# Two convolution stages of a five-stage kernel written out image by image, with neighbouring images interleaved

## The diff under test

Both loops over the images are written out. In the norm stage there are two padded images, and TensorE's order becomes: products of image b, transposes of b + 1, sum of the quarters of b; VectorE normalises b + 1 and makes the positions of b - 1 in image b's turn. In the second offset stage there are two pairs of banks for partial products; TensorE does the products of image b and then the sum of b - 1, the positions follow two images behind, and loads are no longer queued behind the positions of the image just before. The split of the second layer's weights now stands between the offsets of the last image but one and those of the last. `offsets_act` is cut in two, `quarters_act` being its first part.

```diff
@@ -222,12 +222,16 @@
     return mm
 
 
-def offsets_act(act, b, psA, psB, quarters, scale, bias, offs, msk, k):
+def quarters_act(act, b, psA, quarters, k):
 
     act.wait_ge(k.s_conv, since(b + 1))
     act.wait_ge(k.s_sum, since(2 * b))
     for h in range(2):
         act.activation(quarters[:, h, :], psA[:, h, 0:HALF], ACT.Copy).then_inc(k.s_quarters, 1)
+
+
+def offsets_act(act, b, psB, scale, bias, offs, msk, k):
+
     act.wait_ge(k.s_pos, since(2 * b))
     act.wait_ge(k.s_reach, since(b))
     for h in range(2):
@@ -247,7 +251,7 @@
         dve.wait_ge(k.s_offs, since(2 * b + h + 1))
         dve.tensor_tensor(pos[:, h, :], offs[:, h, :], p0n[:, h * HALF:(h + 1) * HALF],
                           ALU.add).then_inc(k.s_pos, 1)
-    dve.tensor_reduce(reach[0:OFF, bass.ds(b, 1)], offs[:], AX.XY, ALU.max,
+    dve.tensor_reduce(reach[0:OFF, b:b + 1], offs[:], AX.XY, ALU.max,
                       apply_absolute_value=True).then_inc(k.s_reach, 1)
 
 
@@ -448,10 +452,9 @@
 
         xs = sb("x", [128, CT, B, PIX])
         xn = sb("xn", [128, CT, PIX])
-        xp = sb("xp", [128, CT, 2, PADW, PADW], F16)
+        xp = sb("xp", [128, 2, CT, 2, PADW, PADW], F16)
         xt = sb("xt", [BP, NB, 2, C], F16)
         gn = gn_buffers(sb)
-        cur = sb("cur", [128, 2 * CT])
         wo32 = sb("wo32", [128, CT * TAPS, OFF])
         wo = sb("wo", [128, 2, CT * TAPS, 32], F16)
         maxes, most = sb("maxes", [128, W_SLOTS + 1]), sb("most", [128, 1])
...
@@ -487,11 +490,13 @@
                 sp.dma_start(xs[:, :, b, :], x[b].rearrange("(k p) i j -> p k (i j)", p=128)
                              ).then_inc(s_img[b], 16)
             wts.load(sp, w1, k)
-            with sp.Fori(0, B) as b:
-                sp.wait_ge(k.s_xthi, since(len(TWOS) * (b + 1)))
-                sp.wait_ge(k.s_xtlo, since(len(TWOS) * (b + 1)))
-                sp.dma_start(xT_d[b], xt[:].rearrange("p t h c -> p (t h c)")).then_inc(k.s_xtout, 16)
-                store_positions_sp(sp, b, pos_d[b], pos, msk, k, by_row=True)
+            for b in range(B + 1):
+                if b < B:
+                    sp.wait_ge(k.s_xthi, since(len(TWOS) * (b + 1)))
+                    sp.wait_ge(k.s_xtlo, since(len(TWOS) * (b + 1)))
+                    sp.dma_start(xT_d[b], xt[:].rearrange("p t h c -> p (t h c)")).then_inc(k.s_xtout, 16)
+                if b:
+                    store_positions_sp(sp, b - 1, pos_d[b - 1], pos, msk, k, by_row=True)
             sp.wait_ge(k.s_xtout, since(16 * B))
             sp.wait_ge(k.s_posout, since(32 * B))
 
@@ -510,29 +515,35 @@
             offset_weights_dve(dve, wo32, wo, maxes2, most2, osc, kept, k, "p1", "m1")
             gn_statistics_dve(dve, s_img, lambda ct, b: xs[:, ct, b, :], gn, k)
             dve.wait_ge(k.s_zero, since(3))
-            with dve.Fori(0, B) as b:
-                dve.tensor_copy(cur[:], gn.cols[:, bass.ds(b, 1), :].rearrange("p b c -> p (b c)")
-                                ).then_inc(k.s_cur, 1)
-                dve.wait_ge(k.s_cur, since(b + 1))
-                dve.wait_ge(k.s_tr, since(len(TWOS) * b))
-                dve.wait_ge(k.s_xphi, since(CT * b))
+
+            def normalised(b):
+                if b:
+                    dve.wait_ge(k.s_tr, since(len(TWOS) * b))
+                    dve.wait_ge(k.s_xphi, since(CT * b))
+                    dve.wait_ge(k.s_xplo, since(CT * b))
                 for ct in range(CT):
-                    img = xs[:, ct, bass.ds(b, 1), :].rearrange("p b q -> p (b q)")
-                    dve.tensor_scalar(xn[:, ct, :], img, cur[:, ct:ct + 1],
-                                      cur[:, CT + ct:CT + ct + 1], ALU.subtract, ALU.mult
+                    dve.tensor_scalar(xn[:, ct, :], xs[:, ct, b, :], gn.cols[:, b, ct:ct + 1],
+                                      gn.cols[:, b, CT + ct:CT + ct + 1], ALU.subtract, ALU.mult
                                       ).then_inc(k.s_xn, 1)
+
+            normalised(0)
+            for b in range(B):
                 for ct in range(CT):
                     dve.wait_ge(k.s_xphi, since(CT * b + ct + 1))
-                    dve.tensor_tensor(xp[:, ct, 1, 1:1 + S, 1:1 + S],
+                    dve.tensor_tensor(xp[:, b % 2, ct, 1, 1:1 + S, 1:1 + S],
                                       xn[:, ct, :].rearrange("p (i j) -> p i j", j=S),
-                                      xp[:, ct, 0, 1:1 + S, 1:1 + S], ALU.subtract
+                                      xp[:, b % 2, ct, 0, 1:1 + S, 1:1 + S], ALU.subtract
                                       ).then_inc(k.s_xplo, 1)
                 for i, ts in enumerate(TWOS):
                     dve.wait_ge(k.s_xthi, since(len(TWOS) * b + i + 1))
                     dve.tensor_tensor(xt[:, ts, 1, :], two(psT, i, ts), xt[:, ts, 0, :],
                                       ALU.subtract).then_inc(k.s_xtlo, 1)
+                if b < B - 1:
+                    normalised(b + 1)
                 wts.largest(dve, maxes, k, b, B)
-                positions_dve(dve, b, offs, p0n, pos, reach, k)
+                if b:
+                    positions_dve(dve, b - 1, offs, p0n, pos, reach, k)
+            positions_dve(dve, B - 1, offs, p0n, pos, reach, k)
             wts.largest_of_parts(dve, maxes, k, B)
             far_flag_dve(dve, reach, kept.rows, kept.far[:, 0:1], k)
             dve.wait_ge(k.s_wmax, since(B + 2))
@@ -546,18 +557,24 @@
             act.wait_ge(k.s_zero, since(3))
             act.wait_ge(k.s_const, since(16 * 7))
             act.wait_ge(k.s_osc, since(2))
-            with act.Fori(0, B) as b:
-                act.wait_ge(k.s_conv, since(b))
+            for b in range(B):
+                if b > 1:
+                    act.wait_ge(k.s_conv, since(b - 1))
                 for ct in range(CT):
                     act.wait_ge(k.s_xn, since(CT * b + ct + 1))
-                    act.activation(xp[:, ct, 0, 1:1 + S, 1:1 + S],
+                    act.activation(xp[:, b % 2, ct, 0, 1:1 + S, 1:1 + S],
                                    xn[:, ct, :].rearrange("p (i j) -> p i j", j=S), ACT.Copy
                                    ).then_inc(k.s_xphi, 1)
-                act.wait_ge(k.s_xtout, since(16 * b))
+                if b:
+                    quarters_act(act, b - 1, psA, quarters, k)
+                    act.wait_ge(k.s_xtout, since(16 * b))
                 for i, ts in enumerate(TWOS):
                     act.wait_ge(k.s_tr, since(len(TWOS) * b + i + 1))
                     act.activation(xt[:, ts, 0, :], two(psT, i, ts), ACT.Copy).then_inc(k.s_xthi, 1)
-                offsets_act(act, b, psA, psB, quarters, osc[:, 1:2], bo, offs, msk, k)
+                if b:
+                    offsets_act(act, b - 1, psB, osc[:, 1:2], bo, offs, msk, k)
+            quarters_act(act, B - 1, psA, quarters, k)
+            offsets_act(act, B - 1, psB, osc[:, 1:2], bo, offs, msk, k)
             wts.split_high(act, kept.inv_of("w1"), k)
 
         @block.tensor
@@ -565,9 +582,11 @@
             pe.wait_ge(k.s_const, since(16 * 7))
             gn_statistics_pe(pe, kept.grp, gn, k)
             pe.wait_ge(k.s_wolo, since(2))
-            with pe.Fori(0, B) as b:
+
+            def transposes(b):
                 pe.wait_ge(k.s_xn, since(CT * (b + 1)))
-                pe.wait_ge(k.s_xtlo, since(len(TWOS) * b))
+                if b:
+                    pe.wait_ge(k.s_xtlo, since(len(TWOS) * b))
                 for t in range(NB):
                     for ct in range(CT):
                         mm = pe.transpose(psT[:, t // 2, (t % 2) * C + ct * 128:
@@ -575,10 +594,15 @@
                                           xn[:, ct, t * BP:(t + 1) * BP], kept.ident[:])
                     if t % 2 or t == NB - 1:
                         mm.then_inc(k.s_tr, 1)
+
+            transposes(0)
+            for b in range(B):
                 pe.wait_ge(k.s_xplo, since(CT * (b + 1)))
                 pe.wait_ge(k.s_quarters, since(2 * b))
                 offset_conv_pe(pe, psA, lambda kt, n, h: wo[:, h, kt * TAPS + n, :],
-                               lambda kt, h: xp[:, kt, h], CT).then_inc(k.s_conv, 1)
+                               lambda kt, h: xp[:, b % 2, kt, h], CT).then_inc(k.s_conv, 1)
+                if b < B - 1:
+                    transposes(b + 1)
                 sum_quarters_pe(pe, b, psB, kept.sel, quarters, k)
 
 
@@ -1101,7 +1125,7 @@
         quarters = sb("quarters", [128, 2, HALF])
         offs, pos, msk = (sb(n, [OFF, 2, HALF]) for n in ("offs", "pos", "msk"))
         reach = sb("reach", [128, B + 2])
-        psA, psB = psum("psA", [128, 2, 512]), psum("psB", [128, 2, 512])
+        psA, psB = psum("psA", [128, 2, 2, 512]), psum("psB", [128, 2, 512])
         class Sem:
             (s_const, s_wo, s_w, s_womax, s_woscale, s_wohi, s_wolo, s_osc, s_wmax, s_wscale, s_whi,
              s_wlo, s_hall, s_hscale, s_zero, s_hphi, s_hplo, s_conv, s_quarters, s_sum,
@@ -1112,24 +1136,8 @@
         k = Sem
```

(111 more changed lines are left out.)

## The program it belongs to

```python
def deform_conv(x, w_p, b_p, w_m, b_m, w_c):
    offset = conv2d(x, w_p, b_p)                 # 3x3, 18 channels out
    m = jax.nn.sigmoid(conv2d(x, w_m, b_m))      # 3x3, 9 channels out
    ...                                          # p = offset + grid
    x_off = ...                                  # bilinear samples of x at p, times m
    return jnp.einsum('bchwn,ocn->bohw', x_off, w_c.reshape(w_c.shape[0], c, N))

h = jax.nn.relu(deform_conv(gn(x), w_p1, b_p1, w_m1, b_m1, w_c1))
x = x + deform_conv(h, w_p2, b_p2, w_m2, b_m2, w_c2)
...                                              # the attention layer
```

## Where the time went without the edit

| | |
|---|---|
| median of 3 runs | 4857.24 us (4856.74 to 4862.69) |
| profiled execution: its own time | 4859.68 us |
| its span | 4857.9 us |
| TensorE matmuls busy | 4245.3 us, 87% |
| VectorE (DVE) busy | 2655.2 us, 55% |
| ScalarE (ACT) busy | 2060.7 us, 42% |
| GpSimd (POOL) busy | 159.3 us, 3% |
| first product of the norm stage | at 48.28 us |
| next stage's first load | at 193.02 us |
| first product of the second offset stage | at 1776.05 us |
| next stage's first load | at 2021.20 us |

### One profiled run, no edit

The page is one execution under the profiler, slowest core; times in us unless marked ns, Lnnn a source line. Parts: engine busy times, 40 slices in busy tenths (PEclk is TensorE's granted clock), DMA queues, the critical chain, the costliest instruction groups (busy, mean ns, idle before and its releaser), DMA issues. The chain is left out here.

```text
span 4857.9 us, 103239 instructions
## 1 busy us (share of the span) xinstructions
PE 4245.3 (87%) x44616; PEld 3259.9 (67%) x44616; DVE 2655.2 (55%) x3859; ACT 2060.7 (42%) x3313; POOL 159.3 (3%) x116
## 2 busy tenths in 40 slices
PE   4499999999999957699999999999995777777776
PEld 2289888988989943376766667666674555555554
DVE  5644444344354246644444444435443988888886
ACT  4634334344344236533333333323333655555553
POOL 0000000000000000000000000000000011101111
PEclk9699999999999988899999999999997999999998
DMA  4322222222222043313122121212212322333332
GB/s 171 85 63 74 75 65 75 86 57 83 65 79 83 28 165 118 111 35 100 50 88 64 56 89 53 88 39 89 77 43 76 84 74 77 91 81 90 83 85 56
DMA packets 158526, 382.73 MB, mean 79 GB/s; under 512 B 37799, under 2 KB 100759, under 8 KB 153933
## 3 DMA queue, kind: packets, MB, share of 16 engines
q1 hardware_dynamic: 158092, 376.50, 25.9%
HBM read 290.39 MB, written 66.18 MB: 73 GB/s over the span
## 5 line engine op out<-in xcount | busy, mean ns | idle before, releaser
L141 PE MATMUL m_ps_y<-weights,m_hh 128*112 128x512 f16 (+1 forms) x6720 | 1354.7, 358 | 21.7 <-DVE m_hh L1405 21.7
L141 PE MATMUL l_ps_h<-l_xo,weights 128*128 128x224 f16 (+1 forms) x13824 | 1197.0, 246 | 0.6 <-ACT l_h L965 0.6
L141 PEld LDWEIGHTS l_ps_h<-l_xo,weights 128*128 128x128 f16 x13824 | 1163.2, 96 | 34.6 <-issue 0.9
L141 PEld LDWEIGHTS m_ps_y<-weights,m_hh 128*112 128x112 f16 x6720 | 838.3, 130 | 453.7 <-DVE m_hh L1405 24.8
L1428 DVE TENSOR_TENSOR m_y<-m_ps_y,m_y 112x512 f16<-112x512 f32 x280 | 177.6, 637 | 712.4 <-ACT m_y L1382 712.4
L1382 ACT ACTIVATE m_y<-m_ps_y 112x512 f16<-112x512 f32 x280 | 154.3, 551 | 824.9 <-PE m_ps_y L141 824.9
L2174 PE MATMUL a_acc<-a_sm,a_v 112*64 112x392 f16 (+7 forms) x6720 | 476.9, 282 | 30.3 <-ACT a_raw L2015 29.7
L2030 ACT ACTIVATE a_sm<-a_ring 112x784 f16<-112x784 f32 (+3 forms) x448 | 310.2, 694 | 319.5 <-PE a_ring L2151 152.6
L1864 DVE SCALAR_TENSOR_TENSOR a_sm<-a_ring,a_sm 112x784 f16<-112x784 f32 (+3 forms) x448 | 359.5, 803 | 104.2 <-ACT a_sm L2030 101.8
L1875 DVE TENSOR_TENSOR a_sm<-a_sm,a_mask 112x1008 f16<-112x1008 f16 (+10 forms) x672 | 416.2, 658 | 0.0
L2174 PEld LDWEIGHTS a_acc<-a_sm,a_v 112*64 112x64 f16 x6720 | 319.2, 114 | 141.4 <-issue 36.5
(11 more groups left out here) (174 smaller groups left out, 3901.2 us busy)
## 6 DMA issues: line engine op xcount, KB each, us to landing
l_cm<-pos_d SPq DMA_DIRECT2D x56, 882.0 KB, 6.4
m_cm<-pos_d SPq DMA_DIRECT2D x56, 882.0 KB, 6.0
h_d<-l_h SPq DMA_DIRECT2D x56, 448.0 KB, 3.2
o_h<-h_d SPq DMA_DIRECT2D x56, 448.0 KB, 3.3
m_h<-h_d SPq DMA_DIRECT2D x56, 448.0 KB, 3.9
l_row<-pos_d SPq DMA_DIRECT2D x56, 441.0 KB, 7.9
m_row<-pos_d SPq DMA_DIRECT2D x56, 441.0 KB, 6.7
q_d<-a_qh SPq DMA_DIRECT2D x16, 1176.0 KB, 5.4
```

Source lines behind the costliest of these rows:

```text
L141: mm = pe.matmul(out, lhs(a), rhs(b), start=start and i == 0, stop=stop and i == 2, skip_group_check=True)
```

## On the chip

The kernel now needs 1.1% less time.

The changed kernel took 4805.17 us in the median of four runs (4803.25 to 4807.10), beside 4858.30 us for the kernel before on the same chip: a ratio of 0.9891, 95% interval 0.9879 to 0.9902. The forecast was 4822 us with a range of 4805 to 4839 us; the time lies 0.2 us inside its lower edge.

A forecast was written before the change was run, and what follows sets the result against it. TensorE was to pace the norm stage, its work about level with DVE's splits and load slots in the second offset stage; 28 - 3 + 9 (27 less 18) = 34 us gave 4822 us, range 4805 to 4839.

The forecast's parts named there:

- The norm stage: Norm stage: TensorE should pace it at 10.7 us an image; seven periods win about 4 us each, 28 us.
- the larger zeroing: Norm stage: zeroing twice the padded image may give back 3 us.
- The second offset stage: Second offset stage: a second pair of banks frees products from copies; 28.7 us an image becomes 23.4, five periods win 27 us.
- the 7.2 us for which the sums waited for ScalarE: Second offset stage before: sums wait 7.2 us or more, as ScalarE copies partial products only behind the next image's whole split.
- the loads' wait: Second offset stage before: the loads after the sums' wait for ScalarE wait for the positions; an image takes 28.7 us.
- The forecast's 22.6 us a turn for TensorE: Second offset stage: TensorE's own work put at 20.4 + 2.2 us; DVE's splits and three load slots called just as long.
- The stage's end: End of second offset stage: 14 us after the last products before, about 32 us after; gives back 18 us.
- the moved split: End of second offset stage: the weights' split of 22.5 us starts behind the last image's products; gives back 18 us.

## Looking back

### Why the forecast held, and which terms were mis-sized

**The main cause.** The changed kernel takes 53 us less because the norm stage became 39.9 us shorter by the traces, mainly as neighbouring images overlap there, and because loads in the second offset stage no longer queue behind positions that are made late (27 to 30 us), less about 16 us for the weights' split, which the change moved behind the last products. With the norm stage written out but kept in its old order the kernel took 4837.9 us instead of 4805.2, and that stage was only 9.1 us shorter than before: the interleaving carries 30.7 of the 39.9 us, three quarters, and the written-out loop the rest.

**The norm stage: right in kind, 15 us too small.** The forecast let TensorE pace it with 10.7 us an image and gave 28 us less 3 for the larger zeroing. Measured were 9.05 us over seven turns (9.38 in the steady part), 41.2 us less 1.6. Two steps were off. First, the rows of before priced TensorE's work at the clock of before: transposes of 3.23 us at a granted clock of 0.50, that is 1.2 GHz, behind a wait of 4.01 us, products of 6.01 us that began at the same clock (0.81 over their length). In the changed stage TensorE waits no longer than 1.34 us in the steady turns, the granted clock is 1.00 (2.4 GHz), and the same work takes 1.74 and 4.94 us. The Trainium skill, "TensorE: Matmul & The Clock Gate", section "Part 1: The HAM clock gate", says that the half rate is the idle state and that activity releases it; the trace agrees with 0.50 behind the wait and 1.00 without one. Second, the pace is then not TensorE's: 4.94 + 1.74 + 1.50 = 8.2 us leave a wait of 1.34 us for VectorE, which is busy for all of 37.54 us in four turns. The forecast had not added up VectorE's turn; in the trace before it was busy for 58.5 us in six turns, 9.8 us each. Either step by itself would not have given the pace: at the clock of before TensorE's 10.7 us would still have been the larger sum. VectorE's rows of one turn after the change:

```profile
84.89 2.20 DVE L539 TENSOR_TENSOR n_xt<-n_psT,n_xt 112x512 f16<-112x512 f32 x4
87.02 1.27 DVE L525 TENSOR_SCALAR n_xn<-n_x,n_cols 128x784 f32<-128x784 f32 x2
88.21 2.54 DVE L370 TENSOR_REDUCE n_maxes<-weights 128x1 f32<-128x2304 f32 x1
90.68 1.02 DVE L252 TENSOR_TENSOR n_pos<-n_offs,n_p0n 27x392 f32<-27x392 f32 x2
91.63 0.95 DVE L254 TENSOR_REDUCE n_reach<-n_offs 27x1 f32<-27x784 f32 x1
92.51 1.84 DVE L533 TENSOR_TENSOR n_xp<-n_xn,n_xp 128x784 f16<-128x784 f32 x2
94.28 2.20 DVE L539 TENSOR_TENSOR n_xt<-n_psT,n_xt 112x512 f16<-112x512 f32 x4
```

One row follows the other without a gap, 9.39 us from the first to its repetition. The same instructions stood in the trace before. No run took work off VectorE; that it sets the pace is read from these rows.

**The second padded image** is not needed for this. With one padded image in the changed order the products still started 9.38 us apart and the kernel took 4803.3 us.

**The second offset stage: right size of the period, wrong reason.** The forecast said that the second pair of banks lets the products go on without the copies, and put the period at 23.4 us; measured were 23.0 us, 5 x 5.95 = 29.7 us for the five periods where 27 stood. That the size came out near was luck, as the banks did not carry it. With one pair of banks the changed kernel took 4802.2 us and kept the period. With the positions stored one image earlier in SyncE's queue, so that loads again stood behind positions made late, it took 4834.0 us with a period of 28.4 us, though both pairs were there. And the kernel before, with nothing changed but the loads put ahead of those stores, took 4828.4 us, 30.8 less, at 23.4 us a period; that stage became 27.5 us shorter. So the old period was the queue's order. The step that failed is the reading of the 7.2 us for which the sums waited for ScalarE: that wait was the one shown, but ScalarE was late because its split began late, and that began late because the loads stood behind a store. With the loads first, and still one pair of banks, the same wait was 0.7 to 3.8 us instead of 6.3 to 7.4. The forecast named the loads' wait as well, but then credited the banks. The forecast's 22.6 us a turn for TensorE in this stage came from rows at a lower granted clock too (0.85 over the five periods before): in a changed turn at a granted clock of 1.00, products and sums take 18.54 and 1.48 us. What else the change did in this stage was a loss: with the loads' order alone it took 256.6 us, with the whole change 269.7.

**The stage's end: right.** 18 us were forecast for the moved split, and the time from the start of the last products to the next stage's load grew from 39.9 to 55.6 us, 15.6. With the split put back over the last products it was 42.7 us, and the kernel took 4791.3 us, 13.9 less than the changed one.

**The sum.** 28 - 3 + 27 - 18 = 34 us were forecast (from 4857.24 us that is 4823, not 4822); the terms measured 41.2 - 1.6 + 29.7 - 15.6 = 53.7 us. Most of the gap is the norm stage's period. It left the time 0.2 us inside the range, which was luck as well.

**What stays open.** What paces the second offset stage at 23 us was not separated: there TensorE is busy for 104.46 of 115.07 us and waits for VectorE, which waits for ScalarE, which waits for loads into three slots. Which part of the loop cost the 9.1 us that writing out wins in the norm stage was not run by itself. By the rows, 3.5 us are the copy of an image's columns that VectorE made in each turn, and 2.3 us a wait of the products for a split that stood behind a table load of 1.28 us; most of that load was hidden, as TensorE transposed for 3.23 us meanwhile. The rest is mostly products that ran faster.

### What to carry to other kernels

When images or tiles are made to overlap, add up each engine's work in one turn, at the clock that TensorE has when it no longer waits: the new pace is the largest of these sums, not the engine that looked busiest in the old order. When a wait names an engine, follow it back until something starts late for no work of its own; here a store in a queue held the loads behind it, and the order of that queue alone made a stage of 284.1 us 27.5 us shorter. Work that runs beside the last image's products (here the weights' split) is nearly free only while it stays there: look at the end of the stage as well as at the period.

### What the runs showed of the hardware that was not expected

In the second offset stage VectorE's operation on 128 x 2 numbers (line 129), which took 0.17 us in the norm stage, took 6.02 us. It started 0.17 us after GpSimd's zeroing of a padded image and ended with it; rows of the kernel before, and the changed kernel shows the same 6.02 us:

```profile
1747.74 6.17 POOL L1170 MEMSET o_hp<- 128x7200 f32 x1
1747.91 6.02 DVE L129 TENSOR_SCALAR o_most<-o_most 128x2 f32<-128x2 f32 x1 [0.53 <-POOL o_most L420]
```

The Trainium skill, "SBUF — State Buffer", section "SBUF: two separate sides", says that GpSimd and VectorE share a pair of ports, that a GpSimd operation or a VectorE operation which uses this pair (one in a two-port mode, for instance) holds it for its whole instruction, and that the other is blocked until then. The rows look like that, but no run here moved the zeroing, or shows which mode the operation ran in.
